# A vision tower on one core: last tokens' states on POOL, other orders on ACT and DVE, bias products in front, fewer zero products

## The diff under test

- The last tokens' states are computed by POOL (`last_tokens`), each step waiting for the one before. The prefix sum of 8 is three shifted additions, and the sum over 62 columns is six halving additions over zeroed padding, which DVE clears at the start.
- POOL reads six more routes, does batch 0's last tokens, issues the 22 selected experts of batch 0, reads ten routes, does batch 1's last tokens, and issues the last 10.
- ACT copies expert block 5 in place of DVE; the logarithm and the exponential of the reciprocal decay are split and reordered.
- DVE copies batch 1's tokens ahead of one product of batch 0.
- 22 zero products ahead of the tokens become 10.
- Layer products of batch 1 go to another PSUM bank, so the first bias products stand ahead of `ffn_in(1)`.

```diff
         def ends_of(b):
             e = ends[:, b, :]
             return (e[:, 0:142], e[:, 0:8], e[:, 8:16], e[:, 16:78], e[:, 80:142],
-                    e[:, 144:152], e[:, 152:160], e[:, 160:168], e[:, 168:176], e[:, 176:238], e[:, 240:241])
+                    e[:, 144:152], e[:, 152:160], e[:, 160:168], e[:, 244:252], e[:, 176:238], e[:, 176:177])
...
+        def layer_of(b, c):
+            return half(ps[0][0], c)
...
-            sp.wait_ge(s_exv, 1)
-            sp.wait_ge(s_exa, 7)
+            sp.wait_ge(s_exa, 8)
...
+            def ends_step(ins, b):
+                ins.then_inc(s_end, 1)
+                counts[0] += 1
+                pool.wait_ge(s_end, counts[0])
+
+            def last_tokens(b):
+                T, B1, C1, Bn, Cn, e8, r8, du8, w8, BC, bcs = ends_of(b)
+                e = ends[:, b, :]
+                pool.wait_ge(s_dl, 2 * b + 1)
+                ends_step(pool.tensor_tensor(du8, slot(b, K0)[:, LR:L], bc(bdt[:, 0:1], [128, TL]), ALU.add), b)
+                pool.wait_ge(s_xc, b + 1)
+                pool.wait_ge(s_u, 2 * b + 1)
+                ends_step(pool.tensor_tensor(du8, du8, u[b][:, LR:L], ALU.mult), b)
+                pool.wait_ge(s_Tc, b + 1)
+                ends_step(pool.tensor_tensor(w8, B1, du8, ALU.mult), b)
+                pool.wait_ge(s_e8, b + 1)
+                ends_step(pool.tensor_tensor(w8, w8, e8, ALU.mult), b)
+                ends_step(pool.tensor_tensor(BC, Bn, Cn, ALU.mult), b)
+                ends_step(pool.tensor_tensor(e[:, 256:264], e[:, 244:252], e[:, 243:251], ALU.add), b)
+                ends_step(pool.tensor_tensor(e[:, 244:252], e[:, 256:264], e[:, 254:262], ALU.add), b)
+                ends_step(pool.tensor_tensor(e[:, 256:264], e[:, 244:252], e[:, 240:248], ALU.add), b)
+                pool.wait_ge(s_r8, b + 1)
+                ends_step(pool.tensor_tensor(w8, e[:, 256:264], r8, ALU.mult), b)
+                ends_step(pool.tensor_tensor(w8, w8, C1, ALU.mult), b)
+                for n in (32, 16, 8, 4, 2, 1):
+                    ends_step(pool.tensor_tensor(e[:, 176:176 + n], e[:, 176:176 + n], e[:, 176 + n:176 + 2 * n], ALU.add), b)
+                ends_step(pool.tensor_tensor(bcs, bcs, du8[:, TL - 1:TL], ALU.mult), b)
+                pool.tensor_tensor(w8[:, TL - 1:TL], w8[:, TL - 1:TL], bcs, ALU.add).then_inc(s_lE8, 1)
+                pool.wait_ge(s_lE8, b + 1)
...
-            picked.update(routes(pool_groups[16:32]))
-            pool.wait_ge(s_exv, 1)
-            pool.wait_ge(s_exa, 7)
-            for g in pool_groups:
-                pool.dma_start(wsel[:, g:g + 1, :, :], ...)
+            picked.update(routes([g for g in pool_groups[16:] if g < GB]))
+            last_tokens(0)
+            pool.wait_ge(s_exa, 8)
+            chosen([g for g in pool_groups if g < GB])
+            picked.update(routes([g for g in pool_groups if g >= GB]))
+            last_tokens(1)
+            chosen([g for g in pool_groups if g >= GB])
...   # ACT
             experts(3)
+            log_decay(0, 1)
             tokens(1, 1)
             end_decay(0)
             ends_copied(0)
             square(whole, 3)
+            rdecay(0, 1)
             experts(4)
             rstd(whole, 3)
-            rdecay(0, 1)
+            experts(5)
+            log_decay(0, 0)
+            rdecay(0, 0)
             experts(6)
             experts(7)
-            rdecay(0, 0)
...   # TensorE
     def ffn_bias(b, c, l):
-                if l == 0 and b == 1 and c == 1:
-                    pe.wait_ge(s_zc, 2)
+                if l == 0 and b == 1:
+                    pe.wait_ge(s_r2, c + 1)
...
-            keep_warm(16, ps[1][0][:, 0:HL])
+            keep_warm(10, ps[1][0][:, 0:HL])
             tokens(0, 0, range(4))
-            keep_warm(6, ps[1][0][:, 0:HL])
             tokens(0, 1, range(4))
...
-            ffn_in(1)
             ffn_bias(1, 0, 0)
             ffn_bias(1, 1, 0)
+            ffn_in(1)
             ffn_out_stacked()
...   # DVE
             weighted(0, 0)
-            decayed(0, 0)
             tokens(1, 1)
             tokens(1, 2)
+            decayed(0, 0)
             counted(0)
             sums(0, 0)
-            ends_first(0)
             sums(0, 1)
-            ends_next(0, 0)
-            experts(5)
-            ends_next(0, 1)
             norm(whole, 3)
             halo(1)
             lanes = lanes_of(0)
             first_out(0, 1)
-            ends_next(0, 2)
             first_state(0, 1)
-            ends_next(0, 3)
...
```

More of the change, by code:

```diff
@@ L106, in tower @@
         resid = [sb(f"resid{b}", [128, HL]) for b in range(B)]
-        ends = sb("ends", [128, B, 244])
+        ends = sb("ends", [128, B, 272])
         safe = sb("safe", [128, 2 * B])
@@ L208, in tower @@
             ["s_E", "s_lE", "s_rE", "s_e8", "s_r8", "s_cr", "s_m", "s_y", "s_yg"])
-        s_Tc, s_zr, s_zc, s_lE8 = sem("s_Tc"), sem("s_zr"), sem("s_zc"), sem("s_lE8")
+        s_Tc, s_zr, s_zc, s_lE8, s_end = sem("s_Tc"), sem("s_zr"), sem("s_zc"), sem("s_lE8"), sem("s_end")
         s_z2, s_rs, s_rsc, s_sq2, s_var2, s_ln2, s_rstd2, s_xn2 = (sem(n) for n in
@@ L214, in tower @@
         s_t1, s_t1c, s_t2, s_t2c = (sem(n) for n in ["s_t1", "s_t1c", "s_t2", "s_t2c"])
-        s_pre, s_ex, s_exv, s_exa = sem("s_pre"), sem("s_ex"), sem("s_exv"), sem("s_exa")
+        s_pre, s_ex, s_exa = sem("s_pre"), sem("s_ex"), sem("s_exa")
         s_bparts = sem("s_bparts")
@@ L357, in experts @@
                 pool.wait_ge(s_pre, k + 1)
+            def ends_step(ins, b):
[26 more added lines that the diff above has]
+                pool.wait_ge(s_lE8, b + 1)
+            counts = [0]
             def bias_parts():
@@ L373, in _, with chosen @@
                 experts(k)
-            picked.update(routes(pool_groups[16:32]))
-            pool.wait_ge(s_exv, 1)
-            pool.wait_ge(s_exa, 7)
-            for g in pool_groups:
-                pool.dma_start(wsel[:, g:g + 1, :, :], wexp[:, bass.ds(picked[g], 1), :, :]).then_inc(s_selp[g // 32][g // 16 % 2], 16)
+            def chosen(groups):
+                for g in groups:
+                    pool.dma_start(wsel[:, g:g + 1, :, :], wexp[:, bass.ds(picked[g], 1), :, :]
+                                   ).then_inc(s_selp[g // 32][g // 16 % 2], 16)
+            picked.update(routes([g for g in pool_groups[16:] if g < GB]))
[5 more added lines that the diff above has]
+            chosen([g for g in pool_groups if g >= GB])
         @block.scalar
@@ L480, in decay, with log_decay, rdecay @@
                 act.activation(half(slot(b, K1), c), half(slot(b, K3), c), ACT.Exp, scale=A[:, 0:1]).then_inc(s_E, 1)
-            def rdecay(b, c):
+            def log_decay(b, c):
                 act.wait_ge(s_E, back(b, c))
                 act.activation(half(rden[b], c), half(slot(b, K1), c), ACT.Ln, bias=ceps[:, 1:2]).then_inc(s_lE, 1)
+            def rdecay(b, c):
                 act.wait_ge(s_lE, back(b, c))
@@ L540, in relu @@
                 act.wait_ge(s_l1 if l == 0 else s_l2, at(b, c))
-                act.activation(half(slot(b, K1), c), half(ps[b][0], c), ACT.Relu).then_inc(s_r1 if l == 0 else s_r2, 1)
+                act.activation(half(slot(b, K1), c), layer_of(b, c), ACT.Relu).then_inc(s_r1 if l == 0 else s_r2, 1)
             def ffn_copy(b, c, l):
@@ L596, in _ @@
             rstd2(0)
+            log_decay(1, 1)
             rdecay(1, 1)
@@ L601, in _ @@
             relu_in(0, 1)
+            log_decay(1, 0)
             rdecay(1, 0)
@@ L714, in residual @@
                 if b == 1:
-                    pe.wait_ge(s_exa, 6)
+                    pe.wait_ge(s_exa, 7)
                 for c in range(2):
@@ L826, in ffn_bias @@
                 pe.wait_ge(s_onehot, 1)
-                if l == 0 and b == 1 and c == 1:
-                    pe.wait_ge(s_zc, 2)
+                if l == 0 and b == 1:
+                    pe.wait_ge(s_r2, c + 1)
                 per, g0 = 128 // GT, (2 * b + c) * GB // 2
                 for i in range(4):
-                    mm(half(ps[b][0], c)[:, 128 * i:128 * i + 128], onehott[:, g0 + per * i:g0 + per * i + per, :], bparts[:, l, :],
+                    mm(layer_of(b, c)[:, 128 * i:128 * i + 128], onehott[:, g0 + per * i:g0 + per * i + per, :], bparts[:, l, :],
                        start=i == 0, stop=False, skip_group_check=True)
@@ L845, in ffn_layer @@
                 per, g0 = 128 // GT, (2 * b + c) * GB // 2
-                to = half(ps[b][0], c)
+                to = layer_of(b, c)
                 for i in range(4):
@@ L865, in ffn_out @@
                 to = half(ps[1][0], c)
+                pe.wait_ge(s_fz if c == 0 else s_zc, c + 1)
                 pe.wait_ge(s_t2c, at(1, c))
@@ L875, in ffn_out_stacked @@
                     pe.wait_ge(s_t2c, c + 1)
-                    last = mm(half(ps[0][0], 0)[64 * c:64 * c + 64, :], woT[:, :], half(slot(0, K3), c), start=True, stop=True)
```

(20 more changed lines are left out.)

## The program it belongs to

```python
h = tok(x)                                    # patches -> rfft -> W, (2, 1024, 64)
# attention block: z = layernorm(h)
x_int, res = split(z @ W_in)
u = swish(causal_conv(x_int, K=4) + conv_b)
dl, Bm, Cm = split(u @ W_x, [16, 80])         # 64 states
delta = softplus(dl @ W_dt + b_dt);  A = -exp(A_log)
dA = einsum('bld,dn->bldn', delta, A)
e = exp(reverse_cumsum(dA shifted by one token))
s = cumsum(delta * u * Bm * e, axis=1) / (e + 1e-12)
y = einsum('bldn,bln->bld', s, Cm) + u * D
h = h + (y * swish(res)) @ W_out
# routed network on layernorm(h): 64 groups of 32 tokens, 16 experts, 1 shared
g = relu(flat @ Wi.T + bi)
for l in range(2):
    g = relu(g @ (Ws[l] + Wr[l, route]).T + bs[l] + br[l, route] + g)
h = h + g @ Wo.T + bo
```

## The kernel as it stood

| | before |
|---|---|
| median of three runs | 99.44 us (99.13 to 103.36) |
| profiled execution, its time | 99.06 us |
| profiled execution, span | 97.3 us |
| busy PE / DVE / ACT / POOL | 86.8 / 55.9 / 55.3 / 43.6 us |
| zero products (L913) | 36 in the records, 10.7 us |
| selected experts' issues on POOL (L378) | 32, 17.3 us |

### Profiler output for the unedited kernel

The page is one execution under the profiler, slowest core; times in us unless marked ns, Lnnn a source line. Parts: engine busy times, 40 slices in busy tenths (PEclk is TensorE's granted clock), DMA queues, the critical chain, the costliest instruction groups (busy, mean ns, idle before and its releaser), DMA issues.

```text
span 97.3 us, 1982 instructions
## 1 busy us (share of the span) xinstructions
PE 86.8 (89%) x613; PEld 46.1 (47%) x613; DVE 55.9 (57%) x117; ACT 55.3 (57%) x94; POOL 43.6 (45%) x67
## 2 busy tenths in 40 slices
PE   5999999974999999996999999679889997999980
PEld 1375534441435455452564333134578332479670
DVE  2007003036406899999768877999898525145260
ACT  0133004056639997974798999869885345533400
POOL 3000089999049999392000899998950000000000
PEclk9999999999999999999999999999999999999999
DMA  1999999999999999500001699999998656302304
GB/s 28 187 205 201 203 186 188 218 261 177 204 297 242 164 200 150 121 0 0 0 3 61 215 307 319 315 319 309 319 321 279 209 185 204 115 0 45 68 5 108
DMA packets 24265, 16.87 MB, mean 173 GB/s; under 512 B 5963, under 2 KB 23054, under 8 KB 24254
## 3 DMA queue, kind: packets, MB, share of 16 engines
q1 hardware_dynamic: 19894, 11.02, 53.8%
q0 software_dynamic: 2080, 4.88, 16.9%
q10 hardware_dynamic: 2280, 0.84, 5.2%
HBM read 7.82 MB, written 0.52 MB: 86 GB/s over the span
## 4 chain that ended last, share of the span: by engine, by line
PE 38%; ACT 24%; DMA 13%; DVE 7%; issue 6%; POOLq 6%; POOL 3%; ACTq 1%; DVEq 0%
DMA cst<-shape_constants 9%; PE ps L707 8%; PE ps L850 6%; POOLq L319 6%; DMA rid<-in_L_ffn_route_id 4%; PE ps L738 4%; ACT xs L473 3%; ACT L467 3%; ACT xs L474 3%; ACT u L463 3%; ACT xs L475 3%; PE ps L815 2%; PE ps L821 2%; DVE xs L1137 2%; PE ps L868 2%
## 5 line engine op out<-in xcount | busy, mean ns | idle before, releaser
L378 POOL DMA_DIRECT2D wsel<-wexp x32 | 17.3, 539 | 10.1 <-issue 9.8
L355 POOL TENSOR_TENSOR wrn<-wrn,wsh 128x512 f32<-128x512 f32 x8 | 13.4, 1680 | 3.2 <-DMA wrn<-in_L_ffn_Wr 2.7
L648 PE MATMUL ps<-xs,weff 128*128 128x512 f32 x32 | 14.4, 592 | 0.0
L913 PE MATMUL ps<-warm 128*128 128x512 bf16 x36 | 10.7, 454 | 1.2 <-DVE warm L1016 1.2
L648 PEld LDWEIGHTS ps<-xs,weff 128*128 128x128 f32 x32 | 5.9, 190 | 6.0 <-issue 5.5
L850 PE MATMUL ps<-wsel,xs 128*32 128x128 f32 x256 | 8.0, 274 | 0.5 <-ACT xs L537 0.3
L541 ACT ACTIVATE xs<-ps 128x512 f32<-128x512 f32 x8 | 4.7, 595 | 5.3 <-PE ps L850 5.3
L850 PEld LDWEIGHTS ps<-wsel,xs 128*32 128x32 f32 x256 | 6.7, 110 | 1.9 <-ACT xs L537 1.3
L707 PE MATMUL ps<-xn,w_conv 64*128 64x512 f32 x32 | 7.4, 601 | 0.0
L438 ACT ACTIVATE tok<-ps 64x512 f32<-64x512 f32 x3 | 3.1, 1045 | 7.4 <-PE ps L648 7.4
L1250 DVE COPY xs<-ps 128x512 f32<-128x512 f32 x6 | 4.1, 690 | 5.2 <-PE ps L859 5.1
(11 more groups left out here) (159 smaller groups left out, 170.8 us busy)
## 6 DMA issues: line engine op xcount, KB each, us to landing
wsel<-wexp SPq DMA_DIRECT2D x32, 128.0 KB, 3.2
wsel<-wexp POOLq DMA_DIRECT2D x32, 128.0 KB, 4.1
xs<-in_x SPq DMA_DIRECT2D x14, 256.0 KB, 8.8
wrn<-in_L_ffn_Wr SPq DMA_DIRECT2D x4, 512.0 KB, 8.1
xs<-in_x ACTq DMA_DIRECT2D x2, 256.0 KB, 6.1
out_tokens<-xs SPq DMA_DIRECT2D x4, 128.0 KB, 2.0
taps<-in_L_attn_conv_k POOLq DMA_DIRECT2D x1, 256.0 KB, 8.6
cst<-shape_constants POOLq DMA_DIRECT2D x1, 160.0 KB, 8.3
```

The lines of the kernel that those rows point to most:

```text
L355: pool.tensor_tensor(wrn[:, l, e:e + 4, :], wrn[:, l, e:e + 4, :], bc(wsh[:, l:l + 1, :], [HID, 4, HID]), ALU.add).then_inc(s_pre, 1)
L378: pool.dma_start(wsel[:, g:g + 1, :, :], wexp[:, bass.ds(picked[g], 1), :, :]).then_inc(s_selp[g // 32][g // 16 % 2], 16)
L648: last = mm(half(ps[b][0], k), weff[:, q, :, :], xs[:, b, 8 * k:8 * k + 8, V * q:V * q + V], start=q == 0, stop=q == 3)
L913: mm(bank, warm[:, 0:128], warm[:, :], start=True, stop=True)
```

## Expected

DVE's last-token addition at 74.13 and TensorE's product with the gated states at 76.7 were taken to bound the kernel together. The sum was 99.44 + 0.9 (late POOL sum) - 0.6 = 99.7 us, range 97.4 to 102.2.

## On the chip

The edit cost 6.3% of the run time.

| | before | changed |
|---|---|---|
| median of four executions | 99.28 us (98.49 to 103.36) | 105.56 us (104.75 to 106.12) |
| ratio, 95% interval | | 1.063 (1.056 to 1.070) |
| span of the profiled execution | 97.3 us | 104.0 us |
| its mean granted clock | 1.00 | 0.967 |
| busy PE / DVE / ACT / POOL | 86.8 / 55.9 / 55.3 / 43.6 us | 87.0 / 53.8 / 55.5 / 51.4 us |

A forecast was written before the change was run, and what follows sets the result against it.

The forecast's parts named there:

- What bounds the stage: Late state-space part of batch 1: DVE and TensorE bound together; a last tokens' sum later than 74.1 us is paid in full.
- POOL's steps: Last-token sums on POOL: 18 steps a batch at an estimated 0.27 us each, 4.9 us a batch.
- my strongest way to slower: POOL steps cost 0.36 us beside busy DVE, delaying gating 3.2 us more, 102.9 us; slower by over 2% had 0.19.
- The route loads: POOL's queue before batch 1's last tokens: ten loads at 0.59 us, 5.9 us, partly hidden if overlapping the issues.
- My sum: POOL's new queue order added up: batch 1's last tokens end at 75.8 in place of 74.1, 1.7 us late.
- the discount: POOL's queue: loads overlapping the DMA issues take back some of the 1.7 us delay, leaving 0.9 late.
- What DVE wins: Last-token sums: about ten short DVE operations per batch go away; the freed DVE shows only if POOL's loads hide wholly.
- The earlier tokens: Batch 1's tokens copied ahead of a 1.64 us product free TensorE up to 1 us earlier; POOL's chain doesn't move.
- The fewer zero products: Ahead of the wait for the constants, which POOL's loads hold back: removing zero products saves nothing.
- The bias products: End of the kernel: batch 1's bias products (0.62 us) move into TensorE's idle time, saving 0.5 us.

## Afterwards

### Why the prediction was wrong

I forecast 99.7 us (97.4 to 102.2), no change as the likeliest. The kernel took 105.56 us against 99.28, 6.3% more. The main cause is where the change puts batch 1's last-token sum: on POOL, behind ten route loads (each reads the expert number of one group into a register), in a stage where DVE and TensorE have nothing else to do. The 22 DMA issues ahead of the loads ended at 65.49, before the sum's last input came at 68.4; the loads held the sum back until 73.98, and its 18 dependent steps took it to 79.09. DVE waited 6.67 us for it, and TensorE idled 4.50 us and then got half its clock for 5.4 us. With that sum alone given back to DVE, the kernel took 0.999 (0.994 to 1.004) of the time before.

- **What bounds the stage: right, but for 0.6 us.** I said that anything later than 74.1 us for the addition of batch 1's last tokens is paid in full. It came at 79.48, 5.35 us later, and the product with the gated states went from 76.87 to 81.62, 4.75 us later. In the kernel before, that product was held for another 0.6 us by the one ahead of it on TensorE.
- **POOL's steps: nearly right in size, with one part in the wrong place.** I estimated 0.27 us a step and 4.9 us a batch; the trace has 0.28 and 5.1 to 5.6. But the rate holds only where DVE is quiet. With the ten loads left out the sum ran beside DVE, and its 16 steps after the last input took 6.3 us, 0.40 us each; DVE still waited 2.42 us, and by the timeline that is the remaining 1.3%. With nine of the steps left out as well, DVE's wait for POOL was gone. I had named such a price, 0.36 us a step beside a busy DVE, as my strongest way to slower, but batch 1's sum of the changed kernel ran beside an idle DVE, so that is not what happened. Its 102.9 us also lay outside my own range.
- **The route loads: the failed term.** I counted ten loads at 0.59 us, 5.9 us, and then took 0.8 us off because they might overlap the DMA issues. They took 9.0 us (64.94 to 73.98), and only the first overlapped an issue, by 0.55 us. The first four took 1.2 to 1.4 us each from start to start, while the DMA engines moved about 300 GB/s, the other six mostly 0.65 us at about 200 GB/s; the six ahead of batch 0's sum, with no transfers, took 0.54 us. I had taken the rate of a quiet stretch for a busy one. With the ten loads left out the ratio fell from 1.063 to 1.013 (1.005 to 1.021). My sum gave the addition at 75.8, discounted to 75.0; it was 79.48. Besides the loads (2.6 us) and the discount, 1.0 us was missing for two handovers: 0.64 us from the last step of batch 0's sum to the first issue, and 0.39 us from the last step of batch 1's to the addition.
- **The clock: no term at all.** Even with 5.35 us of delay in the sum I would have said 104. The low clock came behind the 4.50 us of idle TensorE. With 20 zero products in the gap the delay was the same, the granted clock stayed at 1.00, and the stage took 3.49 us in place of 5.34; the kernel took 104.47 us, ratio 1.050 (1.041 to 1.059). The Trainium skill, TensorE: Matmul & The Clock Gate, section "What's actually happening", says that the throttled state is the default and that activity releases it; the trace agrees, with 0.50 behind the gap and 1.00 when the gap was filled.
- **What DVE wins: less than it looks.** DVE has nine short operations fewer per batch (I had counted about ten), 1.6 us of work. With POOL's chain short enough not to be waited for, the way from the prefix sum to the addition was 6.12 us, against 6.74 before: 0.6 us, since DVE then waits 0.35 us for ACT.
- **The earlier tokens: right that they don't help, for another reason.** TensorE's centering product of batch 1 starts at 43.26 in place of 44.63, of which 0.5 us comes from the earlier start of batch 0's convolution. But the next expert product comes at 45.62 as against 45.77. In TensorE's order a register load of the count of active states stands between, and DVE writes the count at 44.36 (before: 44.51), since the moved product is now ahead of it. TensorE idled 1.28 us there, and the gain was gone.
- **The fewer zero products: right that they save nothing.** The tokens began 1.4 us earlier (9.59 for 11.01) and then waited for the input's DMA (0.49 and 1.38 us), and the convolution began only once the constants had landed, as before. It began at 24.26 in place of 24.75, but that is where the transfers happened to land: with the same zero products and batch 1's sum on DVE, it began at 25.24 and at 25.47 in two traces.
- **The bias products: right.** The end of the kernel, from the second norm's logarithm on, got 0.4 us shorter (I said 0.5; my sum took off 0.6 without naming the other 0.1).
- **The order of queue and sum: neither is good.** With the sum ahead of the loads the addition came at 75.96, 8.26 us behind the prefix sum as against 12.50, but the last ten expert transfers were late, TensorE waited 1.58 and 2.50 us for them, and the ratio was 1.062 (1.055 to 1.070).

Two things stay open. One is why a route load doubles in the busy stretch. The traffic of the expert copies fits every trace: with the sum put ahead of the loads, so that no row of DMA issues stood before them, a load took 0.64 us while the copies ran at 191 GB/s, and 0.54 us for the last two, when they had ended. But no run changed the traffic alone, and for the 1.2 us the sequencer's work behind the row of issues isn't ruled out. The other is whether the rest of the change is worth anything. Its end is 0.4 us shorter by the trace, but with batch 1's sum on DVE the ratio is 0.999 (0.994 to 1.004). The executions behind that ratio have mean clocks of 0.96 to 0.99, where those of the kernel before nearly all have 1.00. The profiled one had 0.50 from 8.7 to 12.1 us. But its convolution waited for the constants after that (1.59 us) and began at 25.47, 0.7 us later than in the kernel before, and this alone uses up the gain at the end. Whether that is chance, and whether the removed zero products have a part in it, wasn't tested.

### What to carry to other kernels

Work moved to an idle engine begins when that engine's queue lets it, so write the queue's order down with durations taken from a stretch that is as busy, register loads included, and set the end of the moved work beside the consumer's need. Price the way from the last input to the result, too: nine short operations hidden between long ones on DVE became a chain of 18 on POOL, of which 16 lay open behind the last input. And where a late result leaves TensorE without work for several microseconds, add the cost of the low clock in the stage behind it: here 5.34 us in place of 3.49.

### What the runs showed of the hardware

- A POOL operation on 128 x 8 elements takes 0.20 us alone, and a chain of them, each waiting for the semaphore of the one before, goes at 0.28 us a step. The same on DVE took 0.13 to 0.16 us.
- A POOL step that begins beside a DVE instruction with two SBUF inputs is held until that instruction ends. With the ten loads left out a step that began at 71.27 took 1.05 us and ended at 72.32, when the pair of scans begun at 69.73 ended too; the one at 73.07 took 0.68 us beside a DVE product from 73.00 to 73.69. With the sum ahead of the loads it was the same (1.05 us, both ending at 70.29). Beside a DVE product with one input in PSUM (72.23 to 72.90) the step at 72.39 took its 0.20 us. The Trainium skill, GPSIMD Engine Reference, section "Specifications", says that GpSimd shares its SBUF interfaces with VectorE and contends with instructions of two SBUF inputs; the trace agrees, and shows that the eight elements wait for a whole 512-element instruction.
- A register load on POOL from SBUF took 0.54 to 1.4 us from start to start. Of the ten behind the 22 issues only the first ran beside a DMA issue of POOL (0.55 us each), the last of them.
